# A transformer block on eight cores: loads of the last stage asked for earlier, weights in parts, output projections between FFN chunks, FFN stores on another queue

### What does this kernel compute?

```python
xn = _layernorm(x, axis=-1)
# attention, 16 heads of 128
q = apply_rope((xn @ Wq + bq) by head); k = apply_rope((xn @ Wk + bk) by head)
v = (xn @ Wv + bv) by head
attn = softmax(einsum('bhqd,bhkd->bhqk', q, k) * scale, axis=-1)
attn = attn * tril            # after the softmax, which runs over all keys
o = einsum('bhqk,bhkd->bhqd', attn, v) back to (B, T, 2048)
a = o @ Wo + bo
# feed-forward, 2048 -> 5120 -> 2048, both weights ternarized:
# q in {-1, 0, 1} by |w| > 0.7*mean|w|, times mean|w|
h = square(relu(einsum('bsd,hd->bsh', xn, ternarize(w_fc))))
f = einsum('bsh,dh->bsd', h, ternarize(w_proj))
x = x + a + f
```

### Which lines change?

Six things are changed.

1. First stage: V's first groups go through 6 row blocks with the first quarter of `wv` and then with the second (before: 4 blocks), and the second quarter is asked for in four parts, one after each of the first four transposes.
2. Second stage: the stores of the FFN's `h` move from SyncE's queue to GpSimd's.
3. End of the second stage: `wo`'s first quarter is loaded in four parts from slot NTILE-56 on (before: at once at NTILE-32); the first two chunks of `h_q` at NTILE-32 and NTILE-24 (before: NTILE); the strips 0 and 1 at NTILE-8 (before: NTILE), 2 and 3 at NTILE (before: NTILE+9), with `h_q` 2 at NTILE+3. VectorE makes the strips 0 to 3 at NTILE-2, -1, +5 and +6 (before: +6, +7, +11, +13).
4. First quarter of the third stage: the output projections of the first 8 blocks are made two by two ahead of the chunks 5, 6, 8 and 9 (before: all after the last chunk), and a block's `cg` is signalled by its last down product.
5. The next quarter's `wo` is loaded in four parts, one each at four successive blocks (10 to 13 of the first quarter, 5 to 8 of the later ones; before: all at block 9, or 4).
6. SyncE asks for the next FFN block's weights (`fcst`) two slots later.

```diff
 def v_item(gi):
-    if gi < 8:
-        return gi % 4, gi // 4
+    if gi < 12:
+        return gi % 6, gi // 6
 def v_pair(s):
-    if s < 4:
-        return s % 2, s // 2
+    if s < 6:
+        return s % 3, s // 3
...
-                loads.setdefault(s + 2, []).extend(fb + 1 for fb in fbs if fb + 1 < NFB)
+                loads.setdefault(s + 4, []).extend(fb + 1 for fb in fbs if fb + 1 < NFB)
...
-                for f in h_store.get(slot, ()):
-                    fb, tc = f // 4, f % 4
-                    sy.wait_ge(sem["sq"], f + 1)
-                    sy.dma_start(out=hT_scr[2*tc:2*tc+2, :, fb, :].rearrange("c p n -> p c n"),
-                                 in_=h_t[f % 4][:].rearrange("p (c n) -> p c n", c=2)
-                                 ).then_inc(sem[f"hst{f % 4}"], 16)
-                if slot == NTILE:
+                if slot == NTILE - 32:
+                    load_hq(sy, 0)
+                if slot == NTILE - 24:
+                    load_hq(sy, 1)
+                if slot == NTILE - 8:
                     load_wpr(sy, 0)
                     load_wpr(sy, 1)
-                    load_hq(sy, 0)
-                    load_hq(sy, 1)
-                if slot == NTILE + 9:
+                if slot == NTILE:
                     load_wpr(sy, 2)
                     load_wpr(sy, 3)
+                if slot == NTILE + 3:
                     load_hq(sy, 2)
...
         def gpsimd_first(g):
             g.wait_ge(sem["x0"], 16)
             load_wv(g, 0)
-            g.wait_ge(sem["xt0"], 16)
-            load_wv(g, 1)
+            for c in range(4):
+                g.wait_ge(sem[f"xt{c % 2}"], 16*(c//2 + 1))
+                load_wv_part(g, 1, c)
...
         def gpsimd_second(g):
-                if slot == NTILE - 32:
-                    load_wo(g, 0)
+                if slot >= NTILE - 56 and slot < NTILE - 24 and slot % 8 == 0:
+                    load_wo(g, 0, (slot - NTILE + 56)//8)
...
+                for f in h_store.get(slot, ()):
+                    fb, tc = f // 4, f % 4
+                    g.wait_ge(sem["sq"], f + 1)
+                    g.dma_start(out=hT_scr[2*tc:2*tc+2, :, fb, :].rearrange("c p n -> p c n"),
+                                in_=h_t[f % 4][:].rearrange("p (c n) -> p c n", c=2)
+                                ).then_inc(sem[f"hst{f % 4}"], 16)
...
         def gpsimd_third(g):
-                if cg == 9 or (cg % 16 == 4 and 1 <= q < 3):
-                    load_wo(g, q + 1)
+                first = 10 if q == 0 else 5
+                if q < 3 and first <= cg % 16 < first + 4:
+                    load_wo(g, q + 1, cg % 16 - first)
...
         def vector_second(v):
-                if slot in (NTILE + 6, NTILE + 7, NTILE + 11, NTILE + 13):
+                if slot in (NTILE - 2, NTILE - 1, NTILE + 5, NTILE + 6):
...
         def scalar_third(s):
             for c in range(4, 10):
                 load_hq(s, c)
-                if c == 5:
+                if c == 4:
                     for b in range(2):
                         s.wait_ge(sem[f"ost{b}"], 16*(NPAIR//2))
-                if c >= 6:
-                    load_oc(s, c - 6)
+                    load_oc(s, 0)
+                if c in (5, 7, 8):
+                    load_oc(s, (5, 7, 8).index(c) + 1)
...
         def tensor_third(t_):
             down_blocks(t_, 0, EARLY, 6, 8)
-            down_blocks(t_, EARLY, NFB, 0, 8)
-            for cg in range(8):
-                t_.wait_ge(sem[f"oq{cg//2}"], 16)
-                output_part(t_, cg, o_c[cg//2], (cg % 2)*128)
+            down_blocks(t_, EARLY, 16, 0, 8)
+            for c in range(4, NFB//4):
+
+                if c in (5, 6, 8, 9):
+                    z = (5, 6, 8, 9).index(c)
+                    t_.wait_ge(sem[f"oq{z}"], 16)
+                    for half in range(2):
+                        output_part(t_, 2*z + half, o_c[z], half*128, False)
+                down_blocks(t_, 4*c, 4*c + 4, 0, 8)
```

More of the change, by code:

```diff
@@ L508, in sync_second @@
             for s, fbs in tern_second.items():
-                loads.setdefault(s + 2, []).extend(fb + 1 for fb in fbs if fb + 1 < NFB)
+                loads.setdefault(s + 4, []).extend(fb + 1 for fb in fbs if fb + 1 < NFB)
             loads.setdefault(0, []).append(0)
-            h_store = at_slot("F", 3)
             o_store = at_slot("A", 3)
@@ L590, in load_wv, with load_wv_part @@
             for c in range(4):
-                g.dma_start(out=wv_b[q][:, 4*c:4*c+4, :].rearrange("p c n -> p (c n)"),
-                            in_=d["wv"][q, :, c*2048:(c+1)*2048]).then_inc(sem[f"wv{q}{c}"], 16)
+                load_wv_part(g, q, c)
+        def load_wv_part(g, q, c):
+            g.dma_start(out=wv_b[q][:, 4*c:4*c+4, :].rearrange("p c n -> p (c n)"),
+                        in_=d["wv"][q, :, c*2048:(c+1)*2048]).then_inc(sem[f"wv{q}{c}"], 16)
         def store_v(g, s):
@@ L650, in gpsimd_second @@
             square = at_slot("F", 2)
+            h_store = at_slot("F", 3)
             scaled = scale_slots()[2]
             for slot in range(8*NWIN + 8):
-                if slot == NTILE - 32:
-                    load_wo(g, 0)
+                if slot >= NTILE - 56 and slot < NTILE - 24 and slot % 8 == 0:
+                    load_wo(g, 0, (slot - NTILE + 56)//8)
                 for m in proj.get(slot, ()):
@@ L676, in gpsimd_second, with load_wo @@
                                     ALU.mult).then_inc(sem["sq"], 1)
[L678 to L690, removed]
+        def load_wo(g, q, c):
+            if c == 0:
+                if q == 0:
+                    g.wait_ge(sem["st"], 64*(NH - 1))
+                    g.wait_ge(sem["pg"], 8*(NH - 1))
+                elif q == 1:
+                    g.wait_ge(sem["fg"], 4*NFB)
+                    g.wait_ge(sem["cg"], 8)
+                    g.wait_ge(sem["ptern"], 20)
+                else:
+                    g.wait_ge(sem["cg"], 16*(q - 1))
+            g.dma_start(out=wo_c[q % 2][:, 4*c:4*c+4, :].rearrange("p h n -> p (h n)"),
+                        in_=d["wo"][q, :, c*2048:(c+1)*2048]).then_inc(sem[f"wo{q % 2}"], 16)
         def load_xc(g, cg):
@@ L919, in tern_proj @@
             if i == 20:
-                v.wait_ge(sem["hqd"], NFB//4)
+                v.wait_ge(sem["cg"], 8)
                 for n in range(4):
@@ L956, in vector_second @@
                                   psum[:, bank:bank+512]).then_inc(sem["oev"], 1)
-                if slot in (NTILE + 6, NTILE + 7, NTILE + 11, NTILE + 13):
-                    tern_proj(v, (NTILE + 6, NTILE + 7, NTILE + 11, NTILE + 13).index(slot))
+                if slot in (NTILE - 2, NTILE - 1, NTILE + 5, NTILE + 6):
+                    tern_proj(v, (NTILE - 2, NTILE - 1, NTILE + 5, NTILE + 6).index(slot))
                 for u, vv in sums.get(slot, ()):
@@ L1132, in scalar_third @@
                 load_hq(s, c)
-                if c == 5:
+                if c == 4:
                     for b in range(2):
                         s.wait_ge(sem[f"ost{b}"], 16*(NPAIR//2))
-                if c >= 6:
-                    load_oc(s, c - 6)
-                if c == 4:
+                    load_oc(s, 0)
+                if c in (5, 7, 8):
+                    load_oc(s, (5, 7, 8).index(c) + 1)
+                if c == 6:
                     s.wait_ge(sem["fg"], 4*NFB)
@@ L1297, in tensor_second, with output_part @@
                     pass
-        def output_part(t_, cg, o_t, c0):
+        def output_part(t_, cg, o_t, c0, last):
             q = cg // 16
@@ L1305, in output_part @@
                 ins = t_.matmul(psum[:, bank:bank+512], o_t[:, h, c0:c0+128],
-                                wo_c[q % 2][:, h, :], start=False, stop=(h == NH-1))
-            ins.then_inc(sem["cg"], 1)
+                                wo_c[q % 2][:, h, :], start=False, stop=(last and h == NH-1))
+            if last:
+                ins.then_inc(sem["cg"], 1)
         def down_blocks(t_, fb0, fb1, t0, t1):
@@ L1319, in down_blocks @@
                                     h_q[c % 3][:, t//2, fb % 4, (t % 2)*128:(t % 2)*128+128],
-                                    qpr[0][:, qslot(0, fb), :], start=(fb == 0), stop=False)
-                if fb % 4 == 3 and t1 == 8:
+                                    qpr[0][:, qslot(0, fb), :], start=(fb == 0), stop=(fb == NFB-1))
+                    if fb == NFB-1:
+                        ins.then_inc(sem["cg"], 1)
+                if fb % 4 == 3 and fb < NFB-1 and t1 == 8:
                     ins.then_inc(sem["hqd"], 1)
@@ L1345, in tensor_third @@
                 t_.wait_ge(sem[f"oc{z % 2}"], 16*((z - 4)//2 + 1))
-                output_part(t_, cg, o_c[z % 2], c0)
+                output_part(t_, cg, o_c[z % 2], c0, True)
         BG_EVAC = {"T": "am", "P": "pev", "F": "relu", "A": "oev"}
```

### What did one profiled run look like?

The page is one execution under the profiler, slowest core; times in us unless marked ns, Lnnn a source line. Parts: engine busy times, 40 slices in busy tenths (PEclk is TensorE's granted clock), DMA queues, the critical chain, the costliest instruction groups (busy, mean ns, idle before and its releaser), DMA issues.

```text
span 3397.7 us, 49264 instructions; the slowest of 8 cores (3348.1 to 3397.7 us)
## 1 busy us (share of the span) xinstructions
PE 3158.8 (93%) x15322; PEld 1518.3 (45%) x15618; DVE 1943.8 (57%) x3309; ACT 1599.4 (47%) x2884; POOL 718.7 (21%) x947
## 2 busy tenths in 40 slices
PE   4999999998999899999999999999987979999998
PEld 1444444444544444444444544444443434444443
DVE  3553434457777687778877887888754132222200
ACT  2441223337777677777777887878760000000000
POOL 0111111112222222222222222222330221221221
PEclk8999999999999999999999999999998989999999
DMA  9999879967787787788878887777788698788753
GB/s 222 263 249 256 270 247 299 295 186 161 154 164 138 146 164 137 152 169 160 166 136 171 162 179 131 162 167 159 158 179 289 197 289 233 246 251 262 250 192 124
DMA packets 832863, 673.94 MB, mean 198 GB/s; under 512 B 684640, under 2 KB 742112, under 8 KB 813664
## 3 DMA queue, kind: packets, MB, share of 16 engines
q1 hardware_dynamic: 783696, 438.47, 54.0%
q0 software_dynamic: 35952, 116.95, 16.1%
q10 hardware_dynamic: 12960, 115.35, 9.5%
HBM read 447.82 MB, written 71.30 MB: 153 GB/s over the span
## 4 chain that ended last, share of the span: by engine, by line
PE 70%; DMA 13%; DVE 5%; issue 5%; SPq 5%; ACT 1%; POOL 1%; ACTq 0%; DVEq 0%; another core or an unknown queue 0%; POOLq 0%
PE psum L1161 13%; PE psum L1343 12%; PE psum L1247 11%; PE psum L1207 9%; PE psum L1237 8%; PE psum L1182 7%; PE psum L1305 5%; DMA pt_big<-p_big 4%; PE psum L1265 4%; SPq L533 3%; DMA pt_sml<-p_sml 3%; DMA x_c<-xp 3%; DVE negm L860 1%; DMA wst<-wpr 1%; DMA h_q<-hT_scr 1%
## 5 line engine op out<-in xcount | busy, mean ns | idle before, releaser
L1207 PE MATMUL psum<-krot,qrot 128*128 128x512 bf16 x2048 | 617.4, 383 | 76.4 <-ACT p_big L1064 56.3
L1247 PE MATMUL psum<-xown,qfc 128*128 128x512 bf16 x2488 | 628.5, 382 | 4.5 <-issue 0.7
L860 DVE TENSOR_REDUCE negm<-psum 128x1 f32<-128x1024 f32 x384 | 466.8, 1221 | 243.3 <-PE psum L1207 240.3
L1343 PE MATMUL psum<-qpr,h_c 128*128 128x512 bf16 x2195 | 494.5, 381 | 32.9 <-DVE qpr L929 30.5
L1064 ACT ACTIVATE p_big<-psum,negm 128x1024 bf16<-128x1024 f32 x320 | 355.7, 1114 | 177.3 <-DVE negm L860 112.8
L1064 ACT ACTIVATE psum<-psum,mfin 128x1024 f32<-128x1024 f32 x384 | 416.6, 1086 | 20.2 <-PE psum L1207 19.8
L1247 PEld LDWEIGHTS psum<-xown,qfc 128*128 128x128 bf16 x2560 | 251.6, 98 | 305.8 <-issue 8.3
L1343 PEld LDWEIGHTS psum<-qpr,h_c 128*128 128x128 bf16 x2240 | 218.6, 98 | 299.7 <-issue 37.5
L995 DVE TENSOR_TENSOR out_c<-psum,x_c 128x512 f32<-128x512 f32 x64 | 44.2, 691 | 523.5 <-POOL x_c L718 311.2
L1207 PEld LDWEIGHTS psum<-krot,qrot 128*128 128x128 bf16 x2048 | 193.3, 98 | 307.6 <-issue 130.4
L1161 PE MATMUL psum<-wv,xown 128*128 128x512 bf16 x1004 | 226.1, 385 | 47.6 <-DMA xown<-xn_t 46.4
(11 more groups left out here) (105 smaller groups left out, 3834.3 us busy)
## 6 DMA issues: line engine op xcount, KB each, us to landing
h_c<-hT_scr ACTq DMA_DIRECT2D x28, 2560.0 KB, 13.3
fca<-wfc SPq DMA_DIRECT2D x80, 512.0 KB, 6.2
pra<-wpr SPq DMA_DIRECT2D x80, 512.0 KB, 6.5
fcst<-wfc SPq DMA_DIRECT2D x40, 1024.0 KB, 6.3
wst<-wpr SPq DMA_DIRECT2D x80, 512.0 KB, 9.3
x_t<-xp SPq DMA_DIRECT2D x32, 1024.0 KB, 6.5
o_c<-o_scr ACTq DMA_DIRECT2D x32, 1024.0 KB, 17.1
ksw<-ke POOLq DMA_DIRECT2D x192, 128.0 KB, 5.8
```

The source lines that it names most:

```text
L860: v.tensor_reduce(negm[:, j, vv, t:t+1], src, axis=ax, op=ALU.max, negate=True).then_inc(sem["smax"], 1)
L1207: ins = t_.matmul(psum[:, c0+b2*512:c0+(b2+1)*512], qrot[h % 2][:, i*128:(i+1)*128], krot[h % 2][:, :, b*256:(b+1)*256], start=True, stop= ...
L1247: ins = t_.matmul(psum[:, bank:bank+512], qfc[fb % 2][:, cb*128:(cb+1)*128], xown[:, cb, tc*512:(tc+1)*512], start=(cb == 0), stop=(cb == ...
L1343: t_.matmul(psum[:, bank:bank+512], h_c[z % 2][:, fb, c0:c0+128], qpr[q % 2][:, qslot(q, fb), :], start=(fb == 0), stop=False)
```

### How long did it take before?

| what | value |
|---|---|
| time, median of 3 runs | 3457.81 us (3419.75 to 3585.54) |
| profiled execution, its own time | 3399.23 us |
| its span on the slowest core | 3397.7 us (cores 3348.1 to 3397.7) |
| PE busy | 3158.8 us, 93% |
| DVE, ACT, POOL busy | 57%, 47%, 21% |
| chain of waits, by engine | PE 70%, DMA 13%, DVE 5%, issue 5%, SP's sequencer 5% |
| DMA | 673.94 MB, mean 198 GB/s |

### What was expected?

TensorE was taken to bound the kernel; 12 + 16 = 28 us less turned the profiled 3399 us into 3371, and the timed runs' lowest, 3420, into about 3393 us, range 3350 to 3445.

### Did it help?

Change in run time: +1.2%.

| what | before | after |
|---|---|---|
| median | 3438.78 us of 4 runs | 3458.42 us of 4 runs (3443.76 to 3766.01) |
| ratio to before | | 1.0124, 95% interval 1.0081 to 1.0167 |
| span of the profiled execution, by core | 3348.1 to 3397.7 us | 3404.0 to 3456.6 us |
| busy PE, DVE, ACT, POOL on the slowest core | 3158.8, 1943.8, 1599.4, 718.7 us | 3169.0, 1958.2, 1601.4, 840.2 us |

The kernel became slower, by 1.24% or about 42 us. The forecast was 3393 us with a range to 3445.

What follows compares the result with a forecast made beforehand.

Steps and rivals of the forecast that it cites:

- The FFN stores on GpSimd's queue: Second stage: takes waits off SyncE but puts issue time before masks; 0, give or take 6 us.
- The strongest way to the other side: Early loads and GpSimd's stores delay masks and transposes about 5 us in 15 heads: 3467 us; over 2% slower: 0.04.
- The first hole: Around the third stage's entry, TensorE waits 24 us for first ternary weights and `h_q`; 12 us expected back.
- The second hole: Third stage, 2780 to 2820 us: TensorE waits 30.5 us for the second quarter's weights; 16 us expected back.
- The start: First stage: 46.4 us of waits for transposed x; freed queues and six x blocks cancel, 0, give or take 8.

### Why was the prediction wrong?

The main cause of the measured outcome is in the second stage, where the forecast had no loss at all: the 16 heads take 1798 us instead of 1754. Two small parts of the change do this. Each was run alone on the kernel before. Asking for the next FFN weights (`fcst`, 1 MB) two slots later made the kernel 1.0123 times as long and the heads 37 us longer; moving the FFN stores to GpSimd's queue made it 1.0104 times as long and the heads 34 us longer. Both together, in the changed kernel, cost 44 us. They do not add up. Part of that is seen: the stores cost 9.7 us in the last head only where `wo` is loaded at once, and in head 8 the late load costs 5 us less with the stores on GpSimd's queue; the rest is not explained. TensorE feels both as longer waits for ScalarE's exponents, 41 us a core in the heads before and 75 after, and ScalarE waits for the large transposes of the probabilities, 42 us a core before and 81 after. With both undone (and the first stage as before), the last head's early loads kept, the heads were as short as before (1745.9 against 1747.6 us on four cores).

Point by point:

- **The later `fcst` load** had no term in the sum. That is the step that failed worst. In three heads (1, 8 and 11, counted from 0) the load moved from before a pair of large transposes to between them, on SyncE's queue, while the head's `wk_t` load (1 MB of float32) ran on GpSimd's. The issue of the second transpose went from 4.8 to 16.4 us in head 1, from 5.1 to 14.6 in head 8 and from 7.7 to 13.1 in head 11 (means of the cores); in head 1 of one core ScalarE then stood 15.56 us before it could overwrite `p_big`, and TensorE 13.2 us behind it. Head 1 took 123.8 us instead of 110.8, and 114.6 with the load put back. In most heads nothing stood differently before that transpose. In head 14, which has no `wk_t` load, the same neighbour just ahead made an issue of 7.5 us and no more.
- **The FFN stores on GpSimd's queue** were forecast as "0, give or take 6", with GpSimd's issue time before masks as the price. The mechanism was another one: masks started as promptly as before (0.2 us after scaling), but stores and transposes took longer next to the weight loads. With the stores alone moved a store took 4.3 us to land instead of 3.5, and of the 128 large transposes that stand where the weight load is asked for (one a head, 8 cores) 66 instead of 45 took over 12 us. In one head of the 16, head 12, the traces of all eight kernels show how, though no run moves this load alone: GpSimd, with the stores in its own queue, asked for the weight load 1.3 us after the transpose and no longer 4.9 us after it, the transpose took 14.1 us instead of about 6, and the head 7.0 us more. The Trainium skill, page "DMA: Bandwidth & Descriptors", section "Queues, rings and completion order", says that each DMA engine turns between the queues it has work for, a packet at a time. By that rule, work moved to a second queue is no longer behind the transposes but among them; the counts above agree in direction, though outside head 12 no run here separates that from the changed times of asking.
- **The strongest way to the other side**, 3467 us, was right in part: it named GpSimd's stores delaying transposes, by about 5 us in each of 15 heads, but also late masks and early loads, which cost nothing, and not the later `fcst` load. The heads lost 44 us and not 75, and unevenly, by which transpose meets which load. That the change stayed within 2%, the outcome given 0.81, owes nothing to the mechanism: 28 us less were forecast, and about 42 us more were measured.
- **The first hole, 12 us back:** mechanism right, and the size too small. TensorE's waits for `h_q` and the first weights fell from 19.8 to 4.5 us (mean of the cores) and it started the ninth sum 20 us earlier after the last exponent, 121 instead of 141 us.
- **The second hole, 16 us back:** this failed. The forecast itself said that VectorE's chain of sums and strips starts no earlier and that the bytes stay the same, and still took half of the 30.5 us from splitting the `wo` load. VectorE's wait of 32.76 us for one `x_c` load behind the `wo` load did go, but in its place came waits for `x_c` and strips of 4 to 17 us each, beside other loads, and the 40th strip ended 281 us after the last exponent instead of 282. So the second hole swallowed the 20 us of the first: TensorE's wait for these weights grew from 32.2 to 48.8 us (mean of the cores), and the third stage took 867 us instead of 868. With the strips spread over all 16 sums of the first quarter they ended at 261 to 268 us and the stage took 847 to 854 us on four cores. So it was the order of VectorE's program that held them, for these 16 us; 32.4 us of TensorE's wait were left.
- **The start, 0 give or take 8:** +10 us. The six blocks ahead of the second `wv` quarter cost what the forecast feared, and the earlier landing of the second block (42 instead of 51 us) brought nothing, as the sixth lands at 81 us in any case. With the first stage put back V (the last product of the first stage's value projection) ended at 497 us instead of 508.

The sum of what happened, mean of the cores: +10, +44 and -1 us, 53 us in the profiled executions; the timed ratio of 1.0124 is about 42 us. What stays open is how the cost of the stores outside head 12 divides between packets of two queues in each other's way and transfers asked for at other moments, why GpSimd comes to its load earlier in head 12, and why 14 us of the later `fcst` load's 37 lie outside heads 1 and 8.

### What carries over to other kernels?

Before moving a load by a slot or two, list what stands next to it in its queue at its new place, for every repetition of the loop and not for one: in three heads of 16 a single number changed the neighbour, and two of them cost 20 us. Stores moved to another engine also move what that engine asks for next: in one head that put a weight load beside a transpose that had been clear of it, for 7 us. A hole that is ended by another engine's program does not shrink when the waiting engine arrives earlier: find the chain that fills it (here sums, then strips) and ask when its first link starts. A part of a change without a term in the sum is a part forecast at zero; run it alone if the sum is this small.

### What did the runs show of the hardware?

The issue of a DMA transpose on SyncE is not a fixed cost. It is 4.2 us for the large ones (median, one core of the kernel before). In each head two large transposes stand where the next head's weight load is asked for. The issue of the second of them took, in means over the cores, one for each head of seven profiled kernels, 9.8 to 16.4 us where a 1 MB load had been asked for less than 3 us before it in SyncE's queue and a weight load ran on GpSimd's (19 cases); 6.7 to 7.8 us with the 1 MB load alone (7); 3.7 to 9.8 us with the weight load alone (79); 3.7 us with neither (7). SyncE is held for all that time, and everything behind it in program order.

Moving 160 stores of 128 KB to GpSimd's queue lengthened the time to landing of that transpose by 1.0 us in the mean (11.0 to 12.0) and that of the stores by 0.8 us (3.5 to 4.3). Half of the first figure comes from the one head in which the weight load now started 1.3 us after the transpose and not 4.9 us after it: there it landed after 14.1 us instead of 6.
